# A selective scan in which VectorE weights three states of sixteen instead of two, with ScalarE's table loads a unit later

### What does this kernel compute?

```python
u = silu(conv(x @ W_x.T));  z = x @ W_z.T
dt = softplus(dt_unproj @ W_dt.T + b_dt)
A_tilde = exp(dt[..., None] * A);  B_tilde = (A_tilde - 1) / (A + 1e-10)
def step(h, ins):                                   # 16 states per channel
    h = A_t * h + B_t * Bp_t[:, None, :] * u_t[:, :, None]
    y_t = einsum('bn,bdn->bd', Cp_t, h)
y = (y + u * D_param) * silu(z);  out = y @ W_out.T
```

### What was edited?

VectorE weights the states 3, 7 and 11 of each tile but the last, instead of 3 and 5. The last tile's list stays. The pieces of the next tile from n = 7 on move one unit later on TensorE and ScalarE; the softplus exponentials (n = 9), logarithm (n = 10) and the first `soft_one` (n = 11) stay. TensorE now issues `mean` ahead of the first half of z; before it came after.

```diff
-    ON_DVE, ON_DVE_LAST = (3, 5), (3, 6, 9, 12, 15)
+    ON_DVE, ON_DVE_LAST = (3, 7, 11), (3, 6, 9, 12, 15)
...
# TensorE
-                        if n == 7:
+                        if n == 8:
                             pe.wait_ge(split, SPLIT * (t + 1) + 2)
                             step_size(t + 1, 1, w0[:])
-                        if n == 8:
+                        if n == 9:
                             pe.wait_ge(u_kept, DC * (t + 1) + 1)
                             u_taps(t + 1, 1, (0, 1), w1[:])
-                        if n == 9:
+                        if n == 10:
                             u_taps(t + 1, 1, (2, 3), w1[:])
-                    if n == 12:
+                    if norm_more and n == 13:
+                        mean(t + 2)
+                    if n == 13:
...
                         z_half(t, 0, w1[:])
-                    if n == 14:
+                    if n == 15:
                         pe.wait_ge(z_kept, DC * t + 1)
                         z_half(t, 1, w1[:])
-                    if norm_more and n == 13:
-                        mean(t + 2)
...
# ScalarE
-                        if n == 7:
+                        if n == 8:
                             silu_u(t + 1, 0, w1[:])
                             exp_tables()
-                        if n == 8:
+                        if n == 9:
                             soft_split(t + 1, 1, w0[:])
-                        if n == 9:
                             soft_exp(t + 1, 0)
                             soft_exp(t + 1, 1)
                         if n == 10:
                             soft_log(t + 1)
                             exp_tables()
                         if n == 11:
                             soft_one(t + 1, 0, w0[:])
+                        if n == 12:
                             silu_u(t + 1, 1, w1[:])
                             exp_tables()
-                        if n == 12:
                             soft_one(t + 1, 1, w0[:])
-                    if n == 13:
+                    if n == 14:
                         silu_z(t, 0, w1[:])
                         exp_tables()
```

### Where does the old version spend its time?

One profiled execution on the slowest core, in us unless ns is written; L12 is line 12 of the kernel. 1 busy time (PEld: TensorE's weight loads), 2 busy tenths in 40 slices (PEclk: granted clock), 3 DMA queues, 4 the chain that ended last, 5 costly groups with the idle time before them and its releaser, 6 DMA issues. The chain is left out here.

```text
span 2081.3 us, 25430 instructions
## 1 busy us (share of the span) xinstructions
PE 1922.7 (92%) x7062; PEld 771.8 (37%) x7062; DVE 1662.5 (80%) x2470; ACT 1047.6 (50%) x1383; POOL 737.5 (35%) x501
## 2 busy tenths in 40 slices
PE   8997999999999999998999997789788889799998
PEld 4441332232332222322444443233333333346665
DVE  5889898998998998964455668999999999955554
ACT  3441666666666666673122225666576567322221
POOL 4662100000000000000000017999999999910000
PEclk9996999999999999999999999999999999899999
DMA  3652122231221211204200004455554455400000
GB/s 102 142 127 58 37 47 43 57 56 44 42 42 42 47 43 42 47 16 135 59 0 0 0 8 120 116 123 117 115 117 117 119 111 159 126 0 20 21 20 21
DMA packets 94672, 138.32 MB, mean 66 GB/s; under 512 B 13728, under 2 KB 52784, under 8 KB 93008
## 3 DMA queue, kind: packets, MB, share of 16 engines
q1 hardware_dynamic: 94544, 136.73, 27.1%
HBM read 110.21 MB, written 26.08 MB: 65 GB/s over the span
## 5 line engine op out<-in xcount | busy, mean ns | idle before, releaser
L915 DVE TENSOR_REDUCE mx<-max_bank 128x1 f32<-128x512 f32 x960 | 618.3, 687 | 62.9 <-PE max_bank L824 62.6
L901 ACT ACTIVATE probs<-score_bank 128x1024 f32<-128x1024 f32 x512 | 497.1, 1021 | 287.9 <-PE score_bank L838 287.7
L824 PE MATMUL max_bank<-ks,qs 96*128 96x512 bf16 x960 | 335.6, 390 | 0.0
L838 PE MATMUL score_bank<-qs,ks 99*128 99x512 bf16 x1024 | 313.5, 389 | 15.8 <-issue 11.1
L1774 POOL TENSOR_TENSOR ring<-u,bc 128x1024 f32<-128x1024 f32 x128 | 301.4, 2363 | 0.0
L1844 PE MATMUL ys_bank<-outs,rec_diag 128*128 128x512 f32 x512 | 255.8, 630 | 42.0 <-POOL outs L1782 21.3
L884 PE MATMUL o_bank<-probs,vg 128*32 128x512 f32 x2048 | 272.7, 605 | 1.0 <-DVE o_sb L934 0.6
L1782 POOL TENSOR_TENSOR outs<-ring,bc 128x1024 f32<-128x1024 f32 x109 | 257.5, 2362 | 22.5 <-DVE ring L2167 22.5
L2016 ACT ACTIVATE a_bank<-dt,decay_s 128x512 f32<-128x512 f32 x256 | 169.6, 684 | 150.8 <-DVE ring L2167 106.4
L784 POOL CAST neg_parts<-neg_max 16x128 bf16<-16x128 f32 x31 | 8.8, 283 | 655.3 <-DVE neg_max L928 655.3
L824 PEld LDWEIGHTS max_bank<-ks,qs 96*128 96x128 bf16 x960 | 94.4, 98 | 278.7 <-DVE mx L915 182.9
(11 more groups left out here) (227 smaller groups left out, 2206.8 us busy)
## 6 DMA issues: line engine op xcount, KB each, us to landing
bc<-bc_scr SPq DMA_DIRECT2D x128, 512.0 KB, 4.9
qk_parts<-parts SPq DMA_DIRECT2D x128, 96.0 KB, 1.9
qs<-qk_parts SPq DMA_DIRECT2D x128, 64.0 KB, 4.3
o_scr<-o_sb SPq DMA_DIRECT2D x32, 256.0 KB, 2.1
ks<-qk_parts SPq DMA_DIRECT2D x16, 384.0 KB, 4.7
xin<-in_x_dram SPq DMA_DIRECT2D x8, 512.0 KB, 4.0
ks<-qk_parts SPq DMA_DIRECT2D x16, 256.0 KB, 3.5
qs<-qk_parts SPq DMA_DIRECT2D x32, 128.0 KB, 4.7
```

Source lines behind the costliest of these rows:

```text
L824: nc.tensor.matmul(max_bank[(r + a) % MB][:], qs[r][0:SROWS, half, j, qt * P:(qt + 1) * P], ks[r][0:SROWS, j, kh * TW:(kh + 1) * TW], star ...
L838: mm = nc.tensor.matmul(score_bank[pair][:, j % 2], ks[r][0:MROWS, j, kt * P:(kt + 1) * P], qs[r][0:MROWS, qh, j, :], start=True, stop=True)
L901: nc.scalar.activation(probs[:, s % 2, 2 * pair:2 * pair + 2], score_bank[pair][:], ACT.Exp, scale=SOFTMAX_SCALE).then_inc(probs_ready, 1)
L915: nc.vector.tensor_reduce(mx[:, a // HU, a % HU:a % HU + 1], max_bank[(r + a) % MB][:], AX_X, ALU.max)\
```

### What were the times without the change?

| what | before |
|---|---|
| median of 3 runs | 2085.96 us (2084.98 to 2087.67) |
| the profiled execution's own time | 2083.06 us |
| its span | 2081.3 us |
| scan, first input to last weighting | about 1264 to 1837 us of the span |
| busy from 1431.05 to 1722.59 us (four tiles, 291.54 us), VectorE | 277.72 us |
| the same, GpSimd | 277.90 us |
| the same, TensorE | 248.16 us |
| the same, ScalarE | 184.99 us |
| weighting on GpSimd, each | 2.36 us, 109 of them |
| weighting on VectorE, each | 1.21 us, 19 of them |

### What was predicted before the run?

VectorE was taken to pace the scan, waiting only for ScalarE's decays. Added weightings 7.9, old waits removed -19.5, packed softplus work 11 and z behind the mean 14 summed to about +13 us: 2099 us, between 2086 and 2108 us.

### Did it help?

The edit cost 0.53% of the run time.

| | before | after |
|---|---|---|
| median | 2085.96 us | 2097.32 us (2095.61 to 2099.48) |
| ratio after to before | | 1.0053, 95% interval 1.0038 to 1.0068 |
| the profiled execution's span | 2081.3 us | 2095.6 us |

The account below looks back on a forecast made before the run.

Parts of the forecast that it names:

- taking work from GpSimd removes nothing from the path: In the scan, GpSimd waits for VectorE's scans and VectorE for no GpSimd input, so fewer GpSimd weightings save 0 us.
- each weighting adds 1.13 us, 7.9 us in all: On VectorE, each of seven new weightings adds the distance between two starts, 1.13 us: +7.9 us.
- all 19.5 us of old decay waits go: In VectorE's scan, the waits for decays behind ScalarE's bursts, all but the one at the start, vanish: -19.5 us.
- the packed softplus work costs 11 us at unit 11: After unit 7's weighting, ScalarE's decays, softplus and logarithm run about 1.6 us late in each of seven tiles: +11 us.
- its own terms: ScalarE's two decay pairs at 1.30 us, softplus about 2.2, logarithm 3.94, another decay, against VectorE's about 8.2 us.
- z behind the mean costs 14 us at unit 15: On TensorE z's first half follows the mean; its decay takes 9.1 us, wanted after 6.9: 2.3 us in six tiles, +14 us.
- The sum: For the whole kernel, 7.9 - 19.5 + 11 + 14, about +13 us, so 2099 us, slower.
- The other side, z in time and the logarithm hidden, 2074 us: TensorE keeps full clock, only 7.9 - 19.5 us remain, about 2074 us; chance of faster by over 0.2%: 0.12.

### Why was the prediction right, and where the runs corrected it?

The main cause of the 11.4 us: VectorE sets the scan's pace (its waits there, but for the one at the start, are 21 of 569.5 us before and 28 of 583.4 us after), and the change gave it seven more weightings and, behind ScalarE, two new waits of 24.2 us that outweigh the 19.4 us of those it took away. They are waits for the decays, the exponentials that ScalarE computes for each unit, one state of the scan in one tile. One comes from the first half of the gate z, which now stands behind the mean on TensorE; the other from the softplus split, which now stands on ScalarE behind the weighting of state 7. With both moved back to their places, and all three states still on VectorE, the kernel took 2074.41 us, 0.9946 of the time before: the two late pieces cost 0.0107, or 22 us, and without them the change would have gained 11 us.

- **That taking work from GpSimd removes nothing from the path.** Right. After the change GpSimd waits 52.3 us for VectorE's scans (22.5 us before) and VectorE 0.2 us for GpSimd. With the list of states alone changed, seven weightings of GpSimd's gone, the kernel took 1.0062 of the time before, not less. It has a limit: with only states 7 and 11 on VectorE, VectorE waited 3.2 us for GpSimd.
- **That each weighting adds 1.13 us, 7.9 us in all.** The distance between starts is 1.13 us again (1521.82 to 1522.95). As a price of the kernel it came out smaller in the two runs that varied it alone. With state 3 weighted twice the scan of the profiled execution was 4.5 us longer, as waits for decays shrank by 2.6 us; with state 3 given back to GpSimd it was 5.2 us shorter, as VectorE's waits grew by 2.2 us. VectorE's busy time counts in full only where no wait behind it changes; this the prediction left out. The medians are too close to settle these sizes.
- **That all 19.5 us of old decay waits go.** 17.5 us of them went, those of the Silu bursts of u, and 0.25 us behind a weighting of state 5; in the trace ScalarE waits 1.42 us for the weighting of unit 7 after its burst is over. The other 1.6 us stood at the logarithm, where a longer wait took their place. That the buffer hides the burst isn't the whole reason: with the states moved and the bursts left at their units, VectorE still waited 1.0 to 2.6 us at unit 8 in six tiles, since the convolution for the burst came late from TensorE: ScalarE waited 9.2 us in all for it, 0.6 us before.
- **That the packed softplus work costs 11 us at unit 11.** 10.65 us were measured, so the size was right, but in part by luck. The prediction took 1.6 us for each tile; its own terms, 2.6, 2.2, 3.94 and a last pair of decays of 1.30 us, less 8.2 us, come to 1.8 us, or to 1.2 us with only the half of that pair that VectorE wants first. Three tiles had 1.21 us and three 1.84 us (the first tile 1.50 us): in the longer ones ScalarE also copies states, 0.17 to 0.20 us each, and VectorE's scans are shorter, 1.21 instead of 1.27 us. With the split alone put back the wait fell from 1.21 to 0.20 us in one tile and the kernel to 1.0020 of before.
- **That z behind the mean costs 14 us at unit 15.** 13.5 us were measured. In one tile the decay came 9.1 us after the mean's start and VectorE wanted it after 6.9 us, as forecast. With the z pieces alone put back, order and units together, these waits were gone and the kernel took 1.0000 of the time before.
- **The sum.** 7.9 + 24.8 - 19.4 = 13.3 us by the rows; the medians give 11.4 us, the two profiled spans 14.3 us, 13.9 us of them in the scan. The 2097.32 us lie in the range of 2086 to 2108 us, 1.7 us from the likeliest time.
- **The other side, z in time and the logarithm hidden, 2074 us.** It was the right picture of what the change lacked: with both pieces back the kernel took 2074.41 us. That the two numbers are so close is in part luck: 4.2 us of decay waits were left in the scan, where the forecast had none, and the scan of the profiled execution was 8.6 us shorter than before (560.9 us), not 11.6 us.

The two prices behind these waits read as follows. A table load took 1.28 us, and the next activation began 1.30 us after it (1518.51 to 1519.81), with the activation before the load ending 0.02 us ahead of it. The Trainium skill, "ScalarE: Activation LUTs", section "What ACT_TABLE_LOAD costs", gives the same 1283 ns for the load, but adds a drain and counts about 2.66 us for a switch. In this trace the two loads and Silu of a burst take 3.2 us together, so the measurement decides, and a switch is taken at 1.3 us.

The mean and z ran slowly behind a time in which TensorE stood still: after 7.23 us without work the granted clock was 0.50, the lower of its levels (1.2 of 2.4 GHz), through all four matmuls of the mean, and 0.63 on average for z. The Trainium skill, "TensorE: Matmul & The Clock Gate", section "What's actually happening", names these two levels and the lower one as the state after idling; the trace agrees. Had the clock been full, mean and z would have taken 1.88 us each, an estimate by the kernel before, where the same four matmuls of z took that; this is 2.9 us less than 3.78 and 2.90 us, more than the 2.25 us that VectorE waited.

### What carries over to other kernels?

When two engines are both over 90% busy, look at who waits for whom before moving work between them: here GpSimd, 277.9 us busy of 291.5 us where VectorE had 277.7 us, was the one that waited. A burst is free where its engine has to wait for a buffer anyway, but each piece moved beside it must be followed to the next instruction that needs its engine: two pieces moved by one unit, one of them also behind another, cost 22 us where the rest of the change was worth 11 us. And work taken off the engine that sets the pace is not a gain of its whole length until the engines that feed it are shown to be ready earlier too.

### What did the runs show that was not expected?

Work that paces the kernel was worth less than its length in both directions: in the profiled executions seven weightings of 1.13 us, 7.9 us, made the scan 4.5 us longer when added and 5.2 us shorter when removed. By the ratios the two steps are 0.0017 and 0.0008, with intervals that overlap the changed kernel's. One reason is TensorE's clock: the same four matmuls of z took 2.90 us at a granted clock of 0.63 and 2.02 us at 0.93, and VectorE's wait moved with them by 0.88 us. Ahead of them stood in both the mean at 0.50, behind 7.23 and 8.35 us without matmuls, so why the clock rose sooner in one stays open. The other is that with less work VectorE overtakes TensorE's pieces: with states 7 and 11 alone on VectorE, ScalarE's waits for TensorE's step size grew from 7.6 to 18.0 us.
